# Attention with a gated feed-forward on one core: another order of the engines' queues, some copies on another engine, and unread products on TensorE

### What does this kernel compute?

```python
def attn(x, qkv_w, out_w):                       # x is the layer norm of the input
    q, k, v = split(einsum('btd,ed->bte', x, qkv_w))      # to heads: b, 16, 1024, 64
    q = q * cos + rotate_half(q) * sin
    k = k * cos + rotate_half(k) * sin
    scores = einsum('bhqd,bhkd->bhqk', q, k) * DH ** -0.5
    p = softmax(where(causal, scores, -inf))
    out = einsum('bhqk,bhkd->bhqd', p, v)                 # back to b, t, 1024
    return einsum('bte,de->btd', out, out_w)

x = x + attn(layernorm(x), qkv_w, out_w)
# gate: softmax(layernorm(x) @ gate_w.T), the two best of 8 experts, an expert counts
# only if at most 320 tokens chose it; then silu feed-forward of the experts that count
x = x + ffn(layernorm(x), gate_w, w1, b1, w2, b2)
return x
```

### Which lines change?

All four lists have another order. Of the copies of turned tiles, `T100`, `T021`, `T030`, `T101` and `T110` go from VectorE to ScalarE, and `T112` goes from ScalarE to VectorE. `Y0` is now in the step that it belongs to. In the first frame ScalarE's item `H1+` (rounding) stands ahead of `XC2 XC3` (token copies). TensorE gets products whose results nobody reads: 4 and 7 of them among the first projections, and 2, 1, 6 and 5 at places of the first frame, each of 256 float32 columns on the full array.

```diff
 PE_ORDER = items("""
-    J0+ J1+ T101- T020 J2+ S12 J3+ T010 P10- P12- P14- S11 V0 V1 T000 T031 T021 T030 S10 Y0- P00 P02
-    S01+ S00+ T111 T112 T100 T110 T102 S02+ Y1- S03+ Q12 Q13 S13+
+    J1+ J0+ T102- T112- T100- S12 J2+ J3+ T021 P10- P12- P14- S10 V0 V1 T020 T030 T031 T010 T000 S11
+    Y1- P00 P02 S02+ S01+ T111 T110 T101 S00+ S03+ Y0 Q13 Q12 S13+
 """)
 DVE_ORDER = items("""
-    S000+ S001+ T111 S011+ T100 T102 S010+ Y10- S021+ T110 S031+ S030+ S020+ Y11- S130+ S131+ T101
-    T020+ Q130+ S121+ S120+ Q131+ Q121+ Q120+ T010+ S110+ T000+ S111+ T021+ T031+ T030+ S100+ S101+
-    Y00 Y01
+    Y10- Y11- S021+ S011+ S020+ S010+ T111 S000+ S030+ S001+ S031+ Y00 Y01 S131+ S130+ T102 T112
+    Q131+ S120+ S121+ Q130+ Q120+ Q121+ S100+ S101+ T020+ T010+ T031+ T000+ S111+ S110+
 """)
 ACT_ORDER = items("""
-    J0+ J1+ S130 J2+ S131 J3+ S001 S121 S120 V0 V1 P1- H0+ S111 S101 S110 S100 T112 S010+ P0 H1+
-    S011+ S021+ S020+ S031+ S030+ S000+
+    S020 J1+ J0+ S131 S130 T100- S001 J2+ S120 S121 J3+ S010 P1- T021 S000 V0 V1 T030 S101 H0+ S110
+    S111 P0 T101 H1+ S100 T110 S021+ S030+ S011+ S031+
 """)
 SP_ORDER = items("""
-    W0+ W1+ A0 X00 A1- X01 X02 X03 A2
+    W0+ W1+ A0 X00 A1- X01 X02 A2 X03
 """)
-PE_EXTRA = {"first": placed("S03+: XT2 XT3", "S13+: XD0"), "over": placed("Y1-: GT0 GT1 GL0 GT2 GL1")}
+PE_EXTRA = {"first": placed("S00+: UO2", "S03+: UO1 XT2 XT3 UR6", "S13+: UR5 XD0"), "over": placed("Y1-: GT0 GT1 GL0 GT2 GL1")}
-PE_OVER = items("T101- Y0- Q12- Q13- P10- P12- P14- Y1-")
-ACT_EXTRA = {"first": placed("S010+: XC2 XC3"), "over": placed("P1-: GC0 GC1 GC2")}
-DVE_EXTRA = {"first": placed("S021+: XR1", "S031+: XQ1", "S020+: XL2 XL3"), "last": placed("Y11-: GN0", "Y01: GN1")}
+PE_OVER = items("T102- T112- T100- Q13- Q12- P10- P12- P14- Y1-")
+ACT_EXTRA = {"first": placed("S021+: XC2 XC3"), "over": placed("P1-: GC0 GC1 GC2")}
+DVE_EXTRA = {"first": placed("S000+: XR1", "S030+: XQ1", "S031+: XL2 XL3"), "last": placed("Y11-: GN0", "Y01: GN1")}
...
+            def unread(count, out_bank):
+                for _ in range(count):
+                    nc.tensor.matmul(out_bank, ident[:, :], y[:, 0:2, :].rearrange("p t d -> p (t d)"), start=True,
+                                     stop=True)
...
+                elif item[0] == "UO":
+                    unread(item[2], o_ps[:, 0:256])
+                elif item[0] == "UR":
+                    unread(item[2], ring_ps[:, 1, 0:256])
...
             turn_xn(1, s_ps[:, 0, 512:1024], False)
+            pe.wait_ge(load_x[0], 16)
+            unread(4, o_ps[:, 0:256])
             pe.wait_ge(xn_split, 2)
             for x in sorted(range(2, 4), key=lambda x: J_RANK[x,]):
                 fill(x)
+            unread(7, o_ps[:, 0:256])
             pe.wait_ge(load_gate, 16)
```

### Where does the old version spend its time?

One profiled execution on the slowest core, in us unless ns is written; L12 is line 12 of the kernel. 1 busy time (PEld: TensorE's weight loads), 2 busy tenths in 40 slices (PEclk: granted clock), 3 DMA queues, 4 the chain that ended last, 5 costly groups with the idle time before them and its releaser, 6 DMA issues.

```text
span 531.1 us, 13516 instructions
## 1 busy us (share of the span) xinstructions
PE 481.7 (91%) x4450; PEld 371.3 (70%) x4450; DVE 462.5 (87%) x1433; ACT 321.6 (61%) x704; POOL 325.2 (61%) x179
## 2 busy tenths in 40 slices
PE   1668999999999999999999999999999999989582
PEld 0446677777777877777777777787778777767461
DVE  5769689989989898999899998989899989989757
ACT  1357766768576666757675867666675767575010
POOL 2616858484929585685849492957668584910445
PEclk9999999999999999999999999999999999999785
DMA  6204526271626153452626162524435271605020
GB/s 190 80 0 128 112 99 136 90 151 62 156 64 159 44 149 83 128 114 87 145 89 148 44 170 62 148 54 143 89 121 121 79 153 79 149 8 130 20 80 1
DMA packets 25930, 54.00 MB, mean 102 GB/s; under 512 B 5936, under 2 KB 13360, under 8 KB 25904
## 3 DMA queue, kind: packets, MB, share of 16 engines
q1 hardware_dynamic: 25040, 52.45, 38.2%
q10 hardware_dynamic: 864, 1.22, 0.7%
HBM read 4.36 MB, written 1.05 MB: 10 GB/s over the span
## 4 chain that ended last, share of the span: by engine, by line
PE 84%; ACT 4%; DVE 4%; POOL 4%; issue 3%; DMA 1%; SPq 0%; DVEq 0%; POOLq 0%; ACTq 0%
PE s_ps L1044 24%; PE o_ps L1089 14%; PE ring_ps L1057 13%; PE o_ps L1071 11%; PE ring_ps L1105 6%; PE ring_ps L1025 5%; PE ring_ps L1016 5%; PE ring_ps L1018 3%; PE ring_ps L1017 3%; ACT v L646 1%; POOL qk L548 1%; PE s_ps L977 1%; ACT xnT L627 1%; PE s_ps L971 1%; DMA y<-in_x 1%
## 5 line engine op out<-in xcount | busy, mean ns | idle before, releaser
L665 ACT ACTIVATE p_head<-p_head,neg_max 128x256 f32<-128x256 f32 (+7 forms) x256 | 196.2, 768 | 84.8 <-DVE neg_max L817 83.7
L817 DVE CUSTOM_DVE_ANT_0 p_head<-s_ps,mask 128x128 f32<-128x128 f32 (+7 forms) x256 | 186.5, 753 | 3.3 <-issue 2.6
L548 POOL TENSOR_TENSOR qk<-qk,cos_s 128x1024 f32<-128x1024 f32 x30 | 71.6, 2388 | 110.9 <-DMA qk_swap<-qk 110.9
L825 DVE COPY pt<-ring_ps 128x512 f32<-128x512 f32 (+2 forms) x176 | 103.4, 610 | 8.5 <-PE ring_ps L1057 6.7
L1057 PE MATMUL ring_ps<-ident,p_head 128*128 128x128 f32 x672 | 91.5, 277 | 4.4 <-ACT v L646 2.0
L557 POOL TENSOR_TENSOR qk_lo<-qk,qk_hi 128x1024 fp32r<-128x1024 f32 x30 | 71.4, 2380 | 34.8 <-ACT qk_hi L655 34.8
L1044 PE MATMUL s_ps<-qk_hi 64*128 64x512 f32 (+2 forms) x384 | 79.6, 409 | 13.3 <-DVE neg_max L817 8.5
L845 DVE SCALAR_TENSOR_TENSOR y<-ring_ps,inv_sum,y 128x128 f32<-128x128 f32 x256 | 72.0, 344 | 21.7 <-PE ring_ps L1105 20.6
L1057 PEld LDWEIGHTS ring_ps<-ident,p_head 128*128 128x128 f32 x672 | 74.6, 141 | 18.9 <-issue 5.8
L1089 PE MATMUL o_ps<-pt,v 128*64 128x256 f32 (+3 forms) x640 | 79.5, 395 | 0.4 <-DVE pt L825 0.4
L552 POOL TENSOR_TENSOR qk<-qk,qk_swap 128x1024 f32<-128x1024 f32 x30 | 71.0, 2368 | 2.4
(11 more groups left out here) (100 smaller groups left out, 552.9 us busy)
## 6 DMA issues: line engine op xcount, KB each, us to landing
regrouped<-by_block SPq DMA_DIRECT2D x256, 120.0 KB, 2.3
qk_swap<-qk SPq DMA_DIRECT2D x64, 256.0 KB, 2.4
y<-in_x SPq DMA_DIRECT2D x4, 256.0 KB, 7.1
w_qk<-in_qkv_wT SPq DMA_DIRECT2D x8, 128.0 KB, 2.1
out_y<-y SPq DMA_DIRECT2D x1, 1024.0 KB, 5.1
cos_s<-in_cos ACTq DMA_DIRECT2D x1, 512.0 KB, 4.5
sin_s<-in_sin ACTq DMA_DIRECT2D x1, 512.0 KB, 5.7
w_v<-in_qkv_wT SPq DMA_DIRECT2D x8, 64.0 KB, 1.9
```

Source lines behind the costliest of these rows:

```text
L548: pool.tensor_tensor(dst[:, hf, :, :], dst[:, hf, :, :], rotary(tab, hf), ALU.mult).then_inc(rope_part, 1)
L665: nc.scalar.activation(rows, rows, ACT.Exp, scale=-1.0, bias=neg_max[:, n:n + 1], accum_out=row_sum[:, b % 2, c, h, j:j + 1]).then_inc(pro ...
L817: nc.vector.tensor_tensor_reduce(probs[c][h][:, p_off(c, j):p_off(c, j) + w], s_bank(c, j, h)[:, 0:w], mask[:, 8 * P - w:8 * P], -1.0, 3.4 ...
L825: nc.vector.tensor_copy(out_rows, in_rows).then_inc(pt_dve[c], 1)
```

### How long did it take before?

| what | before |
|---|---|
| median of the timed runs | 533.09 us |
| the profiled execution, own time | 532.92 us |
| its span | 531.1 us |
| TensorE products (PE) busy | 481.7 us, 91% |
| TensorE weight loads (PEld) busy | 371.3 us, 70% |
| VectorE (DVE) busy | 462.5 us, 87% |
| ScalarE (ACT) busy | 321.6 us, 61% |
| GpSimd (POOL) busy | 325.2 us, 61% |
| share of PE in the chain of work that ended last | 84% |

### What happened to the run time?

Faster: a run takes 1.4% less time than it did.

| what | before | after |
|---|---|---|
| median of the timed runs | 533.55 us (4 runs) | 525.68 us (4 runs, 524.57 to 528.22) |
| ratio | | 0.9855, 95% interval 0.9815 to 0.9896 |
| span of the profiled execution | 531.1 us | 523.9 us |

What follows compares the result with a forecast made beforehand. The prediction took TensorE to bound the middle and a chain over VectorE and ScalarE the start. From 533.1 us it took 1.5 (middle), 1.5 (start) and 1.0 (end), giving 529.1 us, range 524.5 to 533.0.

Steps and rivals of the forecast that it cites:

- The sum: Whole kernel: 533.1 less 1.5 for the middle, 1.5 for the start and 1.0 for the end, giving 529.1 us.
- the stated range: Whole kernel: a time from 524.5 to 533.0 us, around the predicted 529.1 us.
- TensorE bounds the middle: Middle: TensorE is busy 31.57 of 32 us at a granted clock of 1.00, with VectorE close behind at 29.04.
- only TensorE's idle time could be won there: Middle: the possible gain is TensorE's idle time, 0.43 us in 32, some 6 us over 14 steps at most.
- the wait for the copy of the values: Middle: turned tiles wait 2.0 us in all for this copy; with seven turned blocks between instead of six, 1.5 us booked.
- the copies themselves bring nothing: Middle: four copies fewer relieve VectorE by 2.4 us a step and load ScalarE, neither on the chain, so no gain.
- an output product that leaves the last frame: End: the reason named for booking 1 us, while the changed order there had no gain that could be priced.
- the rounding ahead of the token copies: Start: with the rounding first, the remainder, maxima and scores should come about 1.8 us earlier.
- the faster pace: Start: if unread products lift a score pair from 0.63 to 0.39 us, twelve score products save 1.3 us.
- the five unread products: Start: five unread products of 256 columns behind the scores cost about 2.3 us.
- earlier scores: Start: perhaps 0.5 us more, on top of a net near 1 us.
- The way to the other side: Middle: a ring bank freed later behind ScalarE's exponentials, 0.3 us a step, about 536 us; slower by over 0.5%: chance 0.10.

### Why the direction was right and the gain twice what was forecast

**The main cause.** The measured gain is 7.9 us (533.55 to 525.68), 7.2 us in the profiled executions. Of these, 3.0 us lie in the end, where TensorE's wait for a copy that stands behind the layer-norm statistics fell from 4.25 to 2.10 us, 3.7 in the middle and 0.6 in the start. The gain needs two things together: the copies of turned tiles on ScalarE, and an order of TensorE's work that leans on them. With four of the copies moved alone and the old order of TensorE the kernel took 529.24 us, so the copies bring about 4.4 us by themselves, 3.8 of it in the end. The new order with the copies taken back to VectorE took 544.47 us; with them on ScalarE it took 525.68. The last 3.6 us or so, from 529.24 to 525.68, come from the rest of the change, and the traces put most of them into the middle, where the fourteen steps went from 403.73 to 400.52 us (the start gives 0.4 more, the end takes 0.8 back). No run separates TensorE's order there from the new orders of VectorE and ScalarE.

**The sum came out by terms that missed both ways.** The prediction booked 1.5 us for the middle, 1.5 for the start and 1 for the end. The traces show 3.7, 0.6 and 3.0. That the time lies in the stated range is in part luck: two terms were too small by 2 us each and one too large by 1.

**That TensorE bounds the middle** was right: it was busy 286.23 of 288.62 us in ten steps before and 284.51 of 285.16 after. From this the prediction concluded that only TensorE's idle time could be won there. That was wrong. A step went from 28.86 to 28.52 us. The idle time went from 0.24 to 0.07 us a step, which is half of the 0.34; the other half is shorter busy time. Part of that half is fewer changes between kinds of products. The first product behind a change of kind took 0.50 us where the next took 0.39, and the two projections with their three products each took 1.47 us together against 0.90 and 0.80 us apart. "Busy" holds such seams. Putting just those two projections together shortened the busy time by 0.08 us a step in the old kernel and by 0.12 with the copies moved. Moving the copies shortened it by 0.10 us with no change in TensorE's list, so seams are not all of it; the rest is open.

**That the wait for the copy of the values would go** (booked 1.5 us) was right: it took 1.7 us in ten steps, as much as the idle time fell, and is gone from the list of waits.

**That the copies themselves bring nothing** is the step that failed. It was argued from their not being on the chain of waits. A step gained only 0.10 us from them, but in the end of the kernel one copy stood on VectorE behind four additions and 2.4 us of layer-norm statistics, and an output product waited 4.25 us for the bank that this copy empties. Behind the wait the granted clock was 0.50, and that product took 2.08 us, against 1.16 in the kernel that has the copy on ScalarE and no such wait. With the statistics moved behind the copy, and nothing else, the end was 2.7 us shorter and the kernel took 531.14 us; with the copy on ScalarE the end was 3.8 us shorter. The prediction had booked 1 us for the end and named another reason, an output product that leaves the last frame; after the change the end is 3.0 us shorter. Four copies moved with the old order gave 3.8, so the new order is not the better one there: it has its own wait of 2.10 us for a copy behind the statistics, and slow products behind it. The profile before carried the number: the wait was 4.25 us, put down to "issue", and the copy that ended just ahead of it had started 4.1 us behind its tile.

**The start.** The prediction gave 1.8 us for the rounding ahead of the token copies with the maxima behind it, 1.3 for the faster pace, 2.3 back for the five unread products, and 0.5 for earlier scores. The scores behind the rounding came 2.26 us earlier, the pace saved 1.3, and the five unread products took 2.08 us, so the first projection of the next step came 1.46 us earlier, as booked. (The row that the 2.3 us were taken from, 2.05 us for eight products of 128 columns, gives 2.6 for five of 256.) Without any unread product that projection started at 37.45 us, with them at 37.72: the pace rose (0.39 us a pair of products instead of 0.63), and the five products in front ate it. Taken as a whole the unread products are worth 1.3 us by the medians (526.94 against 525.68), with intervals that overlap. Only 0.6 us of the start is left at the first mark of the middle, since the granted clock fell to 0.50 from 46 to 48 us and the values took 3.68 us instead of 2.05. The prediction had no such term. The kernel without unread products had the drop too (3.61 us), and so had the one with the copies back on VectorE (3.63), so neither causes it. The kernel before and the four variants built on its lists took 2.05 us each. So the drop came with the new lists, each time behind scores that had waited 1.86 or 1.87 us for a maximum, against 0.90 to 1.29 us in the others; which part of the lists brings it stays open.

**The way to the other side**, a bank that comes free later because its copy queues on ScalarE, didn't come about; its mirror image did, in the kernel with the copies back on VectorE, at 0.96 us of wait a step.

**Why seams can't just be taken out.** In the old order, putting two projections next to each other made the kernel slower: 538.88 us, and 534.50 against 529.24 us with the copies moved. What stood between two scores was needed there, as it covered two maxima of 1.2 us that VectorE makes one behind the other before the bank of scores is free. With 2.35 us of TensorE work in that place the scores waited 0.26 us; with 2.86 us, as after the change, or 3.17 us, as before, they did not. This explains the longer step. Another 1.8 us of the first loss and 2.6 of the second lie in the start, where scores waited 1.86 and 2.64 us for GpSimd.

### What carries over to other kernels?

An engine that is 99% busy can still get shorter by fewer changes of kind in its list (here 0.08 to 0.12 us a step for one pair of projections), if each consumer's delay between two uses of a buffer stays covered; count for each such pair the work in between against the consumer's time. Work moved off an engine that isn't the bottleneck has to be priced at the edges too, in the first and last frames, where a short copy may queue behind long work that the middle doesn't have. Change the lists of producer and consumer together: here the copies alone brought 4.4 of the 7.9 us, and the new order without them cost 2%.

### What did the hardware show that was not expected?

The granted clock in the records and the pace of the products don't always agree. In the trace before, the stretch from 24.7 to 58 us has a granted clock of 1.00, and a pair of score products of 512 columns takes 0.63 us up to 38.6 us and 0.39 to 0.40 from 42.9 us on. Without the unread products of after the same 0.63 us stand beside a granted clock of 0.50 from 30 to 38 us. Such pairs start 0.43 us apart at the one pace and 0.23 at the other, and 512 columns at 1.2 and 2.4 GHz would be 0.43 and 0.21 us; the product's own duration was the surer sign. The Trainium skill, "TensorE: Matmul & The Clock Gate", section "What's actually happening", says that the slow state is the default and that activity releases the clock; the traces agree, with 0.63 us a pair after sparse work and 0.39 after dense work. In "Seeing it yourself" the same page of the Trainium skill warns that recorded clock events were seen to be unreliable, which the 1.00 beside 0.63 us bears out.

The clock also fell for some microseconds in work that was nearly dense, once behind an idle time of only 1.87 us (0.50 from 46 to 48 us), and the values took 1.6 us longer for it. All three kernels with the new lists show it, behind 1.86 or 1.87 us of idle time; the five with the old lists, behind 0.90 to 1.29 us, do not. In the end of the kernel before it fell behind 4.25 us of idle time and cost about 2 us more than the wait itself: an output product took 2.08 us and the products behind it 4.63, against 1.16 and 3.50 where the copy was on ScalarE and the wait 0.97 us. No run here isolates what made it fall.
